# Attention heads in two float32r parts, two heads to a tile, with alternating score products and biases as row products

### Which function is being tuned?

```python
x = x + tanh(g_xattn[0]) * xattn0(layernorm(x), ctx, ctx, mask)   # 16 heads of 16; biases bq, bk, bv; additive key mask
x = x + tanh(g_ffn[0])   * ffn0(layernorm(x))                     # 8 experts, each takes its 64 best tokens
x = x + tanh(g_xattn[1]) * xattn1(layernorm(x), ctx, ctx)         # no projections, causal mask
x = x + tanh(g_ffn[1])   * ffn1(layernorm(x))                     # shared branch and dense experts, top 2, gate bias
# both attentions: softmax(q k^T / 4) v per head, in float32
```

### Which lines change?

The parts are two float32r numbers instead of three bfloat16 ones, so a head's stack has three products of 16 rows and two more rows (mask and ones): 50 rows of a 64-row half. Two heads share one transpose and one tile of `q_t` and `k_t`. ScalarE writes the high part (twice), VectorE or GpSimd one subtraction. Score products by query of head n and by key of head n - 7 alternate, and the odd lag puts them in different halves of the array's rows. The causal mask is added by two matmuls of half the rows each, over both token tiles. Biases are no longer broadcast by DMA and added by VectorE: a matmul with one row of ones writes them to PSUM ahead of the projection. x is loaded first on SyncE's queue, ctxT, wk and the vector of biases on ScalarE's. ScalarE copies the values of layer 0, and in layer 1 it takes q after 6 of the 14 weight pieces instead of after all.

```diff
-PRODUCTS = 6 * W
-ROWS = (PRODUCTS + 3, PRODUCTS)
+PRODUCTS = 3 * W
+ROWS = (PRODUCTS + 2, PRODUCTS)
+STACK = 64
-LAG = 6
+LAG = 7
...
-            sp.dma_start(ctxT_s[:], ctxT).then_inc(loaded["ctxT"], 16)
-            sp.dma_start(wk_s[:], wk).then_inc(loaded["wk"], 16)
             sp.dma_start(xs[:], x).then_inc(loaded["x"], 16)
-            sp.dma_start(bk_s[:], bk.partition_broadcast(P)).then_inc(loaded["bk"], 16)
...
+            def high(layer, what, t, src):
+                nat, which = ((q_nat, Q_STACK), (k_nat, K_STACK))[what == "k"]
+                act.activation(stacked(nat, t, which[0]).bitcast(F32R), bcast(heads(src), 2, 2), ACT.Copy)\
+                   .then_inc(A[layer][what + "_hi"], 1)
...
+            act.dma_start(ctxT_s[:], ctxT).then_inc(loaded["ctxT"], 16)
+            act.dma_start(wk_s[:], wk).then_inc(loaded["wk"], 16)
+            act.dma_start(vecs[:], vectors).then_inc(loaded["vecs"], 16)
...
+            take_k(0, TURN)
+            take_q(0)
+            act.wait_ge(tg_ready, 1)
+            for t in range(TT):
+                act.wait_ge(v_ps, t + 1)
+                act.activation(v_aug[0][:, t, :, 0:W], heads(bank(SCORE_K[t])[:, D:2 * D]), ACT.Copy, scale=tg[:, 0:1]).then_inc(v_ok, 1)
...
+            high_parts(0, 6)
+            for t in range(TT):
+                act.wait_ge(A[1]["q32_ok"], t + 1)
+                high(1, "q", t, q32[:, t, :])
+            take_q(1)
+            high_parts(6, len(PIECES))
             attention(1)
...
+            def low(layer, what, t, src):
+                dve.wait_ge(A[layer][what + "_hi"], t + 1)
+                dve.tensor_tensor(stacked(nat, t, which[1]).bitcast(F32R), heads(src), stacked(nat, t, 0), ALU.subtract)\
+                   .then_inc(A[layer][what + "_lo"], 1)
...
+                def minus_maxima(n, t):
+                    p, of = of_pair(n)
+                    lo = (0, t * P)[layer]
+                    return pe.matmul(bank(SCORE_K[n % 2])[:, t * S:t * S + S - lo], head_row[of, p % 2, :], mT[of, n // GH, lo:S],
+                                     start=False, stop=(layer == 0), skip_group_check=True)
+                def hide(n, b, causal, name):
+                    _, of = of_pair(n)
+                    to = bank(b).rearrange("p (t s) -> p t s", t=TT)[:, :, 0:P]
+                    pe.matmul(to, identb[of, :], bcast(causal[of, :], 1, TT), start=False, stop=False, skip_group_check=True)
+                    return pe.matmul(to, turned["identb"][of, :], bcast(turned[name][of, :], 1, TT), start=False, stop=True, skip_group_check=True)
...
+                def step(n, m):
+                    if n is not None:
+                        before_by_query(n)
+                        last_q = by_query(n, 0)
+                    if m is not None:
+                        before_by_key(m)
+                        by_key(m, 0)
+                    if n is not None:
+                        last_q = by_query(n, 1)
+                        if layer:
+                            last_q = hide(n, SCORE_Q[n % 2], causal_q, "causal_q")
+                        last_q.then_inc(a["a_ps"], 1)
+                    if m is not None:
+                        minus_maxima(m, 0)
+                        by_key(m, 1)
+                        last_k = minus_maxima(m, 1)
+                        if layer:
+                            last_k = hide(m, SCORE_K[m % 2], causal_k, "causal_k")
+                        last_k.then_inc(a["b_ps"], 1)
...
+            def spread(dst, row, first, n, start=True):
+                return pe.matmul(dst, ones_row[0:1, row, :], vecs[0:1, first:first + n], start=start, stop=False, skip_group_check=True)
```

More of the change, by code:

```diff
@@ L243, in rows_of @@
[L243 to L262, removed]
@@ L266, in build_program @@
[L266 to L278, removed]
@@ L279, in build_program, with stacked, heads, of_pair @@
-        ORDER += [("O", 0, 0), ("O", 1, 0), ("V", NG - 1, 0), ("O", 2, 0), ("O", 3, 0)]
+        N_CONST_FIRST, N_CONST = 7, 25
+        def stacked(nat, t, which):
+            return nat[:, t, :, 0:PRODUCTS].rearrange("p h (r w) -> p h r w", w=W)[:, :, which, :]
+        def heads(ap):
+            return ap.rearrange("p (h w) -> p h w", w=W)
+        def of_pair(n):
+            return n // 2, slice(STACK * (n % 2), STACK * (n % 2) + STACK)
         rounds = []
@@ L354, in _ @@
             chain.then(pool.tensor_scalar(maskr[:, 1, :], maskr[:, 0, :], 10000.0, -10000.0, ALU.mult, ALU.add))
[L355 to L363, removed]
+            ready()
+            chain.then(pool.tensor_copy(k_nat[:, :, :, PRODUCTS].bitcast(F32R), bcast(maskr[:, 1, :], 2, NH)))
+            pool.tensor_tensor(k_nat[:, :, :, PRODUCTS + 1].bitcast(F32R), bcast(maskr[:, 1, :], 2, NH), k_nat[:, :, :, PRODUCTS],
+                               ALU.subtract).then_inc(A[0]["k_mask"], 1)
             const(pool.memset(head_row[:], 0.0))
-            const(pool.memset(mT[:], 0.0))
+            const(pool.memset(mparts[:], 0.0))
             ready()
-            for i in range(2):
+            for first in (0, 2, STACK, STACK + 2):
                 const(pool.affine_select(out=head_row[:], in_=head_row[:], compare_op=ALU.not_equal, fill=1.0,
-                                         base=-GH * i, pattern=[[-1, GH], [0, P]], channel_multiplier=1))
+                                         base=-first, pattern=[[-1, 2], [0, P]], channel_multiplier=1))
                 ready()
@@ L392, in _ @@
             pool.wait_ge(tg_ready, 1)
-            pool.tensor_scalar(v_aug[1][:, :, :, 0:W], ctx_s[:].rearrange("p h t w -> p t h w"), tg[:, 1:2], None, ALU.mult)\
+            pool.tensor_scalar(v_aug[1][:, :, :, 0:W], ctx_s[:].rearrange("p t (h w) -> p t h w", w=W), tg[:, 1:2], None, ALU.mult)\
                 .then_inc(A[1]["v_in"], 1)
-            pool.wait_ge(A[0]["kt_ps"], NG)
-            parts(pool, chain, 1, "k", ctx_s, rk, k_nat, K_PLACES, ALL_HEADS)
+            for t in range(TT):
+                pool.wait_ge(A[1]["k_hi"], t + 1)
+                pool.tensor_tensor(stacked(k_nat, t, K_STACK[1]).bitcast(F32R), heads(ctx_s[:, t, :]), stacked(k_nat, t, 0), ALU.subtract)\
+                    .then_inc(A[1]["k_lo"], 1)
             rstd(1)
@@ L436, in take_k, with take_q @@
                         act.wait_ge(a["kt_ps"], g + 1)
-                        act.activation(k_t[layer][0:ROWS[layer], GH * g:GH * (g + 1), :],
-                                       bank16(banks[g])[0:ROWS[layer], :].rearrange("p (h s) -> p h s", h=GH), ACT.Copy).then_inc(a[f"kt_ok{g}"], 1)
-            def attention(layer):
+                        act.activation(k_t[layer][:, 2 * g:2 * g + 2, :], bank(banks[g]).rearrange("p (j s) -> p j s", j=2), ACT.Copy)\
+                           .then_inc(a[f"kt_ok{g}"], 1)
+            def take_q(layer):
                 a = A[layer]
-                rows, width = ROWS[layer], (2 * S, S + P)[layer]
                 for g in range(NG):
@@ L445, in attention @@
                         act.wait_ge(a["qt_ps"], g + 1)
-                        act.activation(q_t[0:rows, GH * g:GH * (g + 1), :],
-                                       bank16(TURN[g])[0:rows, :].rearrange("p (h s) -> p h s", h=GH), ACT.Copy).then_inc(a[f"qt_ok{g}"], 1)
+                        act.activation(q_t[:, 2 * g:2 * g + 2, :], bank(TURN[g]).rearrange("p (j s) -> p j s", j=2), ACT.Copy)\
+                           .then_inc(a[f"qt_ok{g}"], 1)
+            def attention(layer):
+                a = A[layer]
+                width = (2 * S, S + P)[layer]
                 for g in range(NG):
@@ L470, in _ @@
             act.wait_ge(A[0]["kt_ps"], NG)
-            copies(1, "k", ctx_s, rk, k_nat, K_PLACES, ALL_HEADS)
+            for t in range(TT):
+                high(1, "k", t, ctx_s[:, t, :])
+            act.wait_ge(const_pool, N_CONST)
+            for name, src in (("identb", identb), ("causal_q", causal_q), ("causal_k", causal_k)):
+                for half_ in range(2):
+                    to, of = slice(STACK * half_, STACK * half_ + STACK), slice(STACK * (1 - half_), STACK * (1 - half_) + STACK)
+                    act.activation(turned[name][to, :], src[of, :], ACT.Copy).then_inc(turned_ok, 1)
             act.wait_ge(xnT_ps[1], 1)
@@ L503, in _, with high_parts @@
             table(ACT.Exp, 1)
-            for i, (raw, part_of) in enumerate(PIECES):
-                if i == 0:
-                    act.wait_ge(loaded["w2"], 16)
-                    act.wait_ge(up_ps, CHUNKS - 3)
-                elif i == 4:
-                    act.wait_ge(loaded["w1"], 48)
-                    act.wait_ge(up_ps, CHUNKS)
-                    act.wait_ge(down_ps, CHUNKS - 2)
-                act.activation(part_of[HI], raw, ACT.Copy).then_inc(w_hi, 1)
-            act.wait_ge(A[1]["q32_ok"], TT)
-            act.wait_ge(A[0]["qt_ps"], NG)
-            copies(1, "q", q32, rq, q_nat, Q_PLACES, TWO_HALVES)
+            def high_parts(first, last):
```

(127 more changed lines are left out.)

235 lines of the change are left out of this document (97 added, 138 removed).

### Where does the old version spend its time?

How to read it: one execution, slowest core, us unless ns; L and a number is a source line. 1 busy time by engine, 2 the same in 40 slices (tenths; PEclk the granted TensorE clock), 3 DMA queues, 4 the chain that set the end, 5 groups by cost and what they waited for, 6 DMA issues and landing times.

```text
span 182.8 us, 2892 instructions; the slowest of 8 cores (180.8 to 182.8 us)
## 1 busy us (share of the span) xinstructions
PE 159.9 (87%) x1127; PEld 94.8 (52%) x1127; DVE 92.7 (51%) x247; ACT 64.4 (35%) x109; POOL 38.1 (21%) x64
## 2 busy tenths in 40 slices
PE   6866679998779899999999999967767998999993
PEld 1555537644264434434543543624456764389882
DVE  0389998836559702102110111148796747554864
ACT  2045715665074004222022022679631452154000
POOL 2289950000200130000000000011999300100000
PEclk9999987999988999999999999999996999999999
DMA  7669999999930008999999999910000000000000
GB/s 141 155 140 333 333 308 341 342 308 341 308 151 0 0 2 229 260 326 305 351 326 310 339 317 335 350 62 0 0 2 4 0 4 0 0 0 4 0 29 29
DMA packets 5341, 31.01 MB, mean 170 GB/s; under 512 B 1360, under 2 KB 2000, under 8 KB 3152
## 3 DMA queue, kind: packets, MB, share of 16 engines
q1 hardware_dynamic: 5328, 30.83, 53.1%
HBM read 30.56 MB, written 0.26 MB: 169 GB/s over the span
## 4 chain that ended last, share of the span: by engine, by line
PE 57%; DVE 21%; DMA 9%; ACT 6%; issue 2%; POOL 1%; SPq 1%; POOLq 0%; DVEq 0%; ACTq 0%
PE ps L999 13%; PE ps L1078 10%; DMA wso_s<-in_ws_out 7%; PE ps L1023 5%; PE ps L840 4%; PE ps L858 4%; PE ps L842 3%; DMA xs<-in_x 3%; PE ps L770 2%; PE ps L976 2%; PE ps L1010 2%; PE ps L810 2%; DVE top L671 2%; PE ps L813 2%; DVE mparts L578 2%
## 5 line engine op out<-in xcount | busy, mean ns | idle before, releaser
L999 PE MATMUL ps<-gu_s,k_t 128*64 128x512 f32 x128 | 30.5, 600 | 0.0
L770 PE MATMUL ps<-zerosb 128*128 128x512 bf16 x87 | 26.0, 411 | 4.2 <-DVE zerosb L617 1.0
L457 ACT ACTIVATE probs<-ps 128x512 f32<-128x512 f32 (+1 forms) x32 | 17.2, 543 | 23.5 <-PE ps L844 13.7
L695 DVE TENSOR_TENSOR probs<-probs,ps 128x512 f32<-128x512 f32 x8 | 5.5, 688 | 34.2 <-PE ps L999 32.7
L338 POOL TENSOR_SCALAR rs<-mv 128x2 f32<-128x2 f32 x4 | 0.8, 192 | 97.5 <-DVE mv L542 97.5
L840 PE MATMUL ps<-q_t,k_t 99*128 99x256 bf16 (+1 forms) x64 | 17.0, 278 | 0.1
L842 PE MATMUL ps<-mT,head_row 128*128 128x256 bf16 x64 | 16.3, 276 | 0.0
L770 PEld LDWEIGHTS ps<-zerosb 128*128 128x128 bf16 x87 | 7.8, 104 | 16.2 <-POOL rs L339 2.2
L492 ACT ACTIVATE probs<-ps 128x512 f32<-128x512 f32 x8 | 4.8, 598 | 32.0 <-PE ps L999 32.0
L1023 PE MATMUL ps<-wd_s,probs 128*64 128x256 f32 x128 | 15.2, 381 | 0.0
L999 PEld LDWEIGHTS ps<-gu_s,k_t 128*64 128x64 f32 x128 | 8.3, 136 | 12.4 <-issue 11.7
(11 more groups left out here) (207 smaller groups left out, 291.8 us busy)
## 6 DMA issues: line engine op xcount, KB each, us to landing
gu_s<-in_gate_up SPq DMA_DIRECT2D x8, 2048.0 KB, 18.4
wd_s<-in_down SPq DMA_DIRECT2D x8, 1024.0 KB, 19.1
w_s<-in_w SPq DMA_DIRECT2D x1, 2048.0 KB, 13.9
wsi_s<-in_ws_in SPq DMA_DIRECT2D x1, 512.0 KB, 10.6
w_s<-in_w1s SPq DMA_DIRECT2D x1, 512.0 KB, 11.0
ctxT_s<-in_ctxT SPq DMA_DIRECT2D x1, 256.0 KB, 3.5
wk_s<-in_wk SPq DMA_DIRECT2D x1, 256.0 KB, 3.8
xs<-in_x SPq DMA_DIRECT2D x1, 256.0 KB, 5.2
```

Of the source, the lines that this page charges most:

```text
L457: act.activation(probs[g % 2][:, h, 0:width], bank(SCORE_K[h % 2])[:, 0:width], ACT.Exp).then_inc(a["p_ok"], 1)
L770: pe.matmul(bank(b).rearrange("p (a b) -> p a b", a=4), zerosb[:], bcast(zerosb[:], 1, 4), start=True, stop=True, skip_group_check=True)
L999: last = pe.matmul(bank(banks[j % 2])[64 * e:64 * e + 64, :], xin[:, d, 2 * pair + e, :], gu_s[j % GU_SLOTS][:, w, e, d, :], start=(d == 0 ...
```

### What were the times without the change?

| | us |
|---|---|
| time, median of 3 runs | 184.67 (184.42 to 184.81) |
| profiled execution: its slowest core's span | 182.8 (cores 180.8 to 182.8) |
| x landed, VectorE's first statistics | 6.87 |
| key projection on TensorE | 5.13, for 3.75 |
| first product of scores, layer 0 | 21.46 |
| last values product of layer 0 begins its group | 42.81 |
| q normalized, layer 1 | 124.27 |
| first product of scores, layer 1 | 128.55 |
| last values group of layer 1 | 149.94 |
| products of the last stage begin | 161.54 |
| PE busy 159.9, DVE 92.7, ACT 64.4, POOL 38.1 | |

### What was predicted before the run?

Bounds: the chain from x to first scores, each attention's round of a head group, and the path from x2 to layer 1's scores. 1.6 + 2.0 - 0.5 + 1.4 + 1.0 - 0.2 = 5.3 us off 184.67: 179.4 us, range 175.8 to 182.4.

### Faster or slower?

New time over old: 1.0925, so slower.

| | before | after |
|---|---|---|
| median, 6 runs each | 185.5 us (184.42 to 186.89) | 203.12 us (201.14 to 203.76) |
| ratio | | 1.0925, 95% interval 1.0848 to 1.1001 |
| profiled execution, cores | 180.8 to 182.8 us | 196.2 to 199.7 us |
| mean granted TensorE clock, cores | 0.953 to 0.972 | 0.872 to 0.923 |

The forecast was 179.4 us; the kernel became 17.6 us slower.

The account below looks back on a forecast made before the run.

Parts of the forecast that it names:

- The sum: Whole kernel: 1.6 + 2.0 - 0.5 + 1.4 + 1.0 - 0.2 = 5.3 us off 184.67, or 179.4 us.
- a head's round: Attention 0: about four slots, 0.43 us, with halves overlapping, so VectorE's 689 ns reduction sets the round.
- Three groups of four heads: Attention 0: a group falls from 4.07 to 3.4 us, so three groups save 2.0 us.
- one more head of lag: Attention 0: the longer lag gives back 0.5 us of what the groups save.
- halves of rows overlap: Attention products: halves of columns overlap (1.87 against 2.01 us), and halves of rows were taken to do so too.
- a float32r product costs what a bfloat16 one does: Score products: float32r ones priced from bfloat16 ones, 0.107 us for 256 columns.
- The start: Layer 0, x to first scores: x lands near 5 us, q's split gets shorter, maxima begin 1.6 us earlier.
- Layer 1's earlier q: Layer 1, x2 to scores: q goes ahead of ScalarE's weight parts, first score about 1.4 us sooner.
- The end: Before the last stage: the bias product adds 0.2 us.
- The strongest way to the other side: Whole kernel: no row overlap, bias products, transposes and lag outweigh savings, weight parts precede exponentials: 185.8 us; slower 0.06.

### Why was the prediction wrong?

The main cause: in both attentions, whose score, maxima and causal products now use half of the array's rows, TensorE ran largely at the lower of its two clock levels. It stayed there for 10 to 17.5 us in each attention, against at most 7 us before, and the attentions grew from 20.7 and 24.6 us to 26.45 and 29.75 us (medians of the cores). With the tiles in bfloat16 and halves kept the kernel took 197.5 us; with the same tiles, order and lag but every product over all 128 rows it took 187.9 us on the same chip, at the full clock in both attentions on nearly all cores. Giving up the overlap made the kernel 9.6 us faster. In attention 0, where the count of products was the same too, it went from 25.8 to 20.95 us.

**The sum held all durations at the clock of the kernel before.** That is the step that failed most. The forecast took a head's round as 0.43 us and let VectorE's 0.69 us reduction set the pace, to save 1.5 us net in attention 0 and 1.0 us in attention 1. At the low clock a round took 0.9 us (37.64 to 38.54 us on core 7), which is over VectorE's pace, and the values products took 1.86 instead of 1.00 us. At the full clock the changed attention 0 took 22.0 to 22.1 us (three cores of the run without the bias products of q, k and v), so of the 5.8 us that it grew by, some 4.4 us are the clock's. The Trainium skill, TensorE: Matmul & The Clock Gate, under "What's actually happening", says that a monitor sets the clock by how busy TensorE has been. In this trace 13.71 us of 14 were shown busy at a granted clock of 0.51, and in the run with bfloat16 and all rows 18.23 of 20.9 us at 1.00, so the busy time of a profile doesn't tell whether the clock will hold.

**Three groups of four heads were to save 0.67 us each in attention 0**, from one interval of 4.07 us between the values products of one group and the next. That was over-sized even at the full clock: before, the three intervals were 4.07, 3.62 and 2.8 us, and with bfloat16 tiles in halves and no bias products they were 3.56, 3.55 and 2.8 us, while from the first score to the first values products it took 0.4 us longer, with one more head of lag. Attention 0 then took 20.5 us, 0.2 us less than before and not 1.5.

**That halves of rows overlap** was right: products of the two kinds start 0.01 us apart, and with bfloat16 tiles at the full clock a round of six took 0.46 us in halves and 0.69 us over all rows. The same page of the Trainium skill, "Part 3: Packing small matmuls — row/col tiling", says that tiles in different row groups overlap; these starts agree.

**That a float32r product costs what a bfloat16 one does** was wrong. At the full clock, attention 0 took 22.0 to 22.1 us in float32r and 20.5 us in bfloat16, both in halves and without the bias products; before, it took 20.7 us. The forecast took 0.107 us for a product of 256 columns from the bfloat16 ones; in float32r such products stood up to 0.22 us apart, and a round in halves took 0.52 us. So even at the full clock the change as made would not have gained in attention 0. In the whole kernel the number format was worth 203.1 to 197.5 us, by medians on different chips whose times before were within 0.5 us.

**The start was forecast 1.6 us earlier and came 3.5 us later.** The forecast let the key projection end at 8.9 us as before and named the bias products as a cost without giving them a size. On the profiled core TensorE waited for the bias vector, which landed at 7.3 us, ran eight one-row products for 3.6 us at half pace, and ended the key projection at 15.3 us. Without the bias products of q, k and v the first score came at 21.05 instead of 25.5 us, 1.0 us earlier than before, and the kernel took 199.3 us. x landed only 0.5 us sooner, 6.35 for 6.87 us, beside the other queue's loads; the key weights took 6.7 us to land where they had taken 3.8, issued at 1.23 us in both.

**Layer 1's earlier q** was right in kind and over-sized. ScalarE takes q ahead of eight of its weight pieces, and this was to bring the first score 1.4 us sooner; from the experts' first product to that score the medians won 0.5 us. On the two profiled cores the time from adding the experts' output to turning q went from 6.0 to 5.05 us; from there the first score came 1.8 us later in both, though the turning itself was 0.24 us shorter. Part of the rest stood in TensorE's own queue: the first token tile of q was ready at 135.9 us, and the turning began behind nine products of zeros, put there to keep TensorE busy, at 136.5 us.

**The end** was to lose 0.2 us for the bias products of the last stage's gates and lost 2.3 us. The 0.8 us ahead of the last stage are nearly all these: two one-row products for 0.38 and 0.31 us on the profiled core. The other 1.5 us fell in the stage itself, on six of the cores, at a granted clock of 0.91 for 1.00. The runs in bfloat16 kept the gate's bias products and had this loss on four, one and two cores, so it goes with the clock and not with those products; why the clock falls there is open.

**The strongest way to the other side** was given as 185.8 us, with halves that don't overlap, and bias products, float32 transposes and lag that cost more than the splits save. Halves do overlap, and the bias products did cost; but the clock, which cost most, was not in it, so it had the side right and the main reason not.

What stays open: how halves bring the clock down and hold it there. They don't always. Without the bias products, attention 0 kept the full clock on three cores of eight in float32r and on six in bfloat16, with its halves as they were, while attention 1 fell on all eight in both. It isn't the overlap that starts it, as in the changed kernel the clock fell 2.5 to 5.5 us ahead of the first product that could overlap, on every core and in both attentions. Whether it is the height of the products, or the changes between half-height and full-height ones, isn't shown: full-height zeros put into each round of halves made things worse (214.2 us, and 207.7 against 199.3 us without bias products), and the float32r run with full-height scores but maxima and causal products in halves kept its clock in attention 0 until 49.5 us and lost it for over 40 us in attention 1 on six cores. The Trainium skill, TensorEngine Tiling (Array Packing), under "Key Properties", says that a change of tiling mode drains TensorE. The 1.28 us that a round took in the run with full-height float32r scores, with heights mixed, fits that, but float32r products are in that round too, and no run here separates the two.

### What carries over to other kernels?

Packing two heads into halves of the rows shortened a round at the full clock (0.46 for 0.69 us in bfloat16) and lost more by the clock; read the granted clock over the packed stretch on all cores before counting such a gain, and price it at both levels. A bias as a one-row product is cheap in columns but not in TensorE's queue, least of all ahead of the first projection, when TensorE is slow and its vector is one more load to wait for. A wider number format for stationary operands should be priced from its own rows, not from those of the narrow one. And an interval between two groups is worth its saving only where both kinds of products run; measure each interval before multiplying one.

### What else the runs showed

- Cores that run one program differ widely: without the bias products attention 0 took from 22.0 us (granted clock 1.00) to 30.0 us (0.60) in one execution. Such a spread gives the price of the clock for nothing.
- In the changed kernel the granted clock in the records was 1.00 on core 0 from 8 to 16 us, while its bias products and key projection took 3.76 and 3.78 us, as at half pace; the query projection of the key projection's shape took 1.99 us. At a kernel's start the products' own durations tell more than that column.
- Float32r weight loads of 50 rows and 128 columns took 182 ns at the least and 285 ns in the median (core 0), where bfloat16 ones of 99 rows had a mean of 107 ns before. Over 128 rows the float32r ones took 186 ns at the least and 190 in the median (core 0 of the run with full-row scores), so fewer rows don't shorten them.
